# The third expert stage's down product as three rounded products instead of one full-precision product

## The chip, the cores and the metric

The kernel runs on one core of one Trainium2 chip. The core has five engines, each with an instruction queue of its own: TensorE (PE: matrix products, and its weight loads, PEld), VectorE (DVE), ScalarE (ACT), GpSimd (POOL) and SyncE (SP), which here issues the DMAs. Queues are worked off in order; between engines only semaphores wait. The metric is the device time of one execution in microseconds; lower is better.

## The reference, cut to what matters

Eight blocks are added one after another to a token stream of 16 x 256 tokens of 128 features; ahead of each the stream is normalized. Four are mixers, four are expert blocks. The change is in the expert block of layer 2: every token goes to one of four experts, chosen from its position's score, and each expert is a two-layer net with relu, 128 to 512 to 128 features:

```python
x = x + _L2_ffn_ref(_layernorm(x), W1, b1, W2, b2, Wu, bu)
# per expert e:  h = relu(x @ W1[e] + b1[e]);  y = h @ W2[e] + b2[e]
# result: for each token its expert's y, scaled by the step weight (a mask of one row per expert)
```

Around it stand the mixer of layer 2 (attention with a short convolution) and the mixer of layer 3 (a recurrence over the sequence with exponentials), followed by a last expert block with gates.

## The kernel before, in words

Tokens are worked in 8 groups of 512. The function `flow` holds everything behind the first mixer as one long software pipeline. Its clock is the list of *chunks*: one chunk is one slice of 128 hidden units of one expert block for one group. The first expert stage has 33 chunks a group, the second 8, the third 16 (4 experts of 4 chunks), the fourth 8. In every engine's program a loop runs over the chunk numbers; ahead of each chunk it issues the *steps* due there (parts of mixers, normalization, routing), from the tables `MOE_STEPS` and `ATT_STEPS`; `Plan.place` turns a table's offset into a chunk number. No scheduler runs: order is what the tables say, and each engine waits on semaphores.

A chunk of the third stage before the change:

- TensorE, `gate_up`: three products of rounded numbers (high x high, low x high, high x low; `mm3`, L100 to L102) into bank `flow_G`.
- ScalarE, `activate` (L1394): relu with bias out of the bank into one of 8 buffers (`flow_a`, `flow_b`; `B_RING`).
- TensorE, `down_expert` (L1183), 5 chunks later (`DIRECT_LAG`): one full-precision product, which the trace shows as two passes, added into bank `ypsum` (experts 0 and 2) or `flow_U` (experts 1 and 3).
- After an expert's four chunks VectorE, `expert` (L1501): adds the bias, multiplies by the step mask, and adds to the running sum (L1508; the fourth one, L1514, writes `y_features`).

The first stage already has the other way, called *pairs* here: `rounded` (L1232, ScalarE) rounds the activation into `flow_ahi`, `rest` (L1878, GpSimd) subtracts to get the low part `flow_alo`, and the down product is `mm3` 3 chunks behind (`DOWN_LAG`), with rings of 4 buffers.

Between the chunks of a group g of the third stage run, for the group before: `y_turn` (L950, transposing `y_features`), the residual addition (L1464), normalization (L1471, L1481, on GpSimd L1839 and L1844 for the reciprocal root, then `xn_tokens` L1490), `x_turn` (L960), the high and low parts of the normalized stream (L1232, `xn_lo` L1519); and the mixer of layer 3: `project` and `receptance` (L100 to L102 into `flow_side`), VectorE's L1710 to L1724, GpSimd's `exponent` (L1856), ScalarE's exponentials (L1368), GpSimd's `products` (L1863, L1865), VectorE's `den` (L1730) and `num` (L1736), GpSimd's `numerator` (L1870, L1871), VectorE's quotient with a reciprocal (L1744 to L1756), then the routing of layer 3 (L1586 to L1669, many small operations).

SyncE loads the step masks as rows broadcast over the partitions into a tile of their own, `flow_step_masks`; the other masks go through a ring of 5 slots, `flow_mask`.

## Time and profile before

| what | value |
|---|---|
| runs timed | 1823.02, 1825.9, 1826.11 us; median 1825.9 us |
| the profiled execution | 1828.53 us, its span 1826.8 us, mean granted TensorE clock 0.958 |
| busy over the span | PE 90%, DVE 71%, ACT 48%, POOL 34% |
| third stage, first to last L1183 | 1274.9 to 1631.4 us |
| one steady group of it | 41.73 us: PE busy 36.12, DVE 33.58, ACT 17.89, POOL 9.48 |

A row of a timeline reads: start, length, engine, line, operation, what it writes and reads, how many; in brackets how long its engine stood idle before and who released it. In a chain of waits, a piece's length is the time by which it moves the end, which for overlapped matrix products is their spacing and not their full length.

### The profile page before, as it was taken

Reading aid. Unit: us, or ns where it says so; the run is one execution under the profiler, and the core shown is the slowest. Engines: PE = TensorE matmul, PEld = TensorE weight load, DVE = VectorE, ACT = ScalarE, POOL = GpSimd, SP = SyncE. Lnnn points to the kernel's source line nnn. Section 1 sums busy time; section 2 is a strip of 40 time slices with the busy share of each in tenths; the row PEclk is TensorE's granted clock in tenths of the full one; section 3 lists DMA queues with packets and bytes.
Section 4 is the critical chain, followed back from the end, with each engine's and each line's share of the span. In section 5 each row is a group of like instructions: output and inputs, shape, how many; then the busy total and the mean of one; then the engine's idle time right before and its main releaser. Section 6 shows DMA issues by size and latency. Waiting matters only on the chain.

```text
span 1826.8 us, 25144 instructions
## 1 busy us (share of the span) xinstructions
PE 1644.8 (90%) x7956; PEld 1252.6 (69%) x7956; DVE 1295.0 (71%) x3066; ACT 879.1 (48%) x1662; POOL 619.8 (34%) x609
## 2 busy tenths in 40 slices
PE   6989997699999999999999988989888888887899
PEld 6979997577777777776777655666555555555565
DVE  5552446687778787877777867877557788877865
ACT  3612414565555555555555555455534444452442
POOL 2940302355554545454545432221011222210100
PEclk9989977699999999999999999999999999989999
DMA  5002001486333333333334472231001000112233
GB/s 90 1 2 25 1 1 42 119 195 148 95 97 92 98 91 97 93 92 96 93 96 116 112 190 70 71 97 39 24 12 36 24 30 24 53 39 67 86 104 93
DMA packets 131636, 134.83 MB, mean 74 GB/s; under 512 B 57106, under 2 KB 75794, under 8 KB 131506
## 3 DMA queue, kind: packets, MB, share of 16 engines
q1 hardware_dynamic: 121360, 132.29, 27.5%
q10 hardware_dynamic: 10146, 0.94, 0.5%
q8 instruction: 65, 1.06, 0.2%
q14 instruction: 65, 0.53, 0.1%
HBM read 127.87 MB, written 5.31 MB: 73 GB/s over the span
## 4 chain that ended last, share of the span: by engine, by line
PE 42%; DVE 18%; issue 9%; ACT 7%; SPq 2%; DMA 2%; POOL 1%; DVEq 0%; POOLq 0%; ACTq 0%
PE flow_G L100 4%; PE flow_G L102 4%; PE flow_G L101 4%; PE ypsum L1202 3%; PE flow_U L100 2%; PE flow_U L101 2%; PE flow_U L102 2%; DVE flow_phi L1555 2%; PE ypsum L100 2%; PE ypsum L101 2%; DVE flow_a L1780 2%; PE ypsum L102 2%; PE flow_U L1183 2%; DVE flow_a L1786 2%; PE ypsum L1183 1%
## 5 line engine op out<-in xcount | busy, mean ns | idle before, releaser
L1878 POOL TENSOR_TENSOR flow_alo<-flow_a,flow_ahi 128x512 fp32r<-128x512 f32 x264 | 340.6, 1291 | 334.0 <-ACT flow_ahi L1232 333.3
L100 PE MATMUL flow_G<-xn_hi,flow_hi 128*128 128x512 f32 x520 | 280.1, 539 | 35.0 <-DVE flow_a L1780 23.5
L1780 DVE TENSOR_TENSOR flow_a<-flow_G,flow_mask 128x512 f32<-128x512 f32 x256 | 175.4, 685 | 125.8 <-ACT flow_G L1399 107.2
L1399 ACT ACTIVATE flow_G<-flow_G 128x512 f32<-128x512 f32 x256 | 149.0, 582 | 156.4 <-PE flow_G L102 156.0
L1232 ACT ACTIVATE flow_ahi<-flow_a 128x512 fp32r<-128x512 f32 x264 | 165.4, 627 | 100.3 <-DVE flow_a L1786 99.4
L1786 DVE TENSOR_TENSOR flow_a<-flow_U,flow_a 128x512 f32<-128x512 f32 x296 | 204.7, 692 | 9.9
L102 PE MATMUL flow_G<-xn_hi,flow_lo 128*128 128x512 f32 x520 | 209.3, 403 | 0.0
L101 PE MATMUL flow_G<-xn_lo,flow_hi 128*128 128x512 f32 x520 | 209.2, 402 | 0.0
L100 PEld LDWEIGHTS flow_G<-xn_hi,flow_hi 128*128 128x128 f32 x520 | 100.4, 193 | 104.9 <-issue 44.1
L100 PE MATMUL flow_U<-xn_hi,flow_hi 128*128 128x512 f32 x328 | 133.9, 408 | 10.6 <-DVE flow_a L1786 7.9
L101 PE MATMUL flow_U<-xn_lo,flow_hi 128*128 128x512 f32 x328 | 131.6, 401 | 0.0
L102 PE MATMUL flow_U<-xn_hi,flow_lo 128*128 128x512 f32 x328 | 131.2, 400 | 0.0
L101 PEld LDWEIGHTS flow_G<-xn_lo,flow_hi 128*128 128x128 f32 x520 | 100.6, 194 | 37.9 <-issue 29.3
L102 PEld LDWEIGHTS flow_G<-xn_hi,flow_lo 128*128 128x128 f32 x520 | 99.7, 192 | 24.2
L100 PE MATMUL ypsum<-flow_ahi,flow_hi 128*128 128x512 f32 x264 | 104.9, 397 | 1.6 <-ACT y_features L1232 1.6
L101 PE MATMUL ypsum<-flow_alo,flow_hi 128*128 128x512 f32 x264 | 104.5, 396 | 0.0
L102 PE MATMUL ypsum<-flow_ahi,flow_lo 128*128 128x512 f32 x264 | 103.4, 392 | 0.0
L1839 POOL TENSOR_TENSOR ln_var<-ln_moments,eps 128x4 f32<-128x4 f32 x48 | 10.2, 213 | 266.6 <-DVE ln_moments L1481 266.6
L1394 ACT ACTIVATE flow_a<-flow_G,ffn_b 128x512 f32<-128x512 f32 x64 | 43.8, 685 | 107.5 <-PE flow_G L102 107.5
L100 PEld LDWEIGHTS flow_U<-xn_hi,flow_hi 128*128 128x128 f32 x328 | 62.5, 191 | 38.0 <-DVE flow_a L1786 18.6
L1394 ACT ACTIVATE flow_b<-flow_G,ffn_b 128x512 f32<-128x512 f32 x64 | 43.8, 685 | 91.6 <-PE flow_G L102 91.5
L1490 DVE TENSOR_SCALAR xn_tokens<-x,ln_moments,ln_rstd 128x128 f32<-128x128 f32 x192 | 75.8, 457 | 12.8 <-POOL ln_rstd L1844 12.1
(559 smaller groups left out, 3917.0 us busy)
## 6 DMA issues: line engine op xcount, KB each, us to landing
flow_mask<-mask_rows_top SPq DMA_DIRECT2D x512, 128.0 KB, 3.1
flow_mask<-mask_rows_top SPq DMA_DIRECT2D x64, 256.0 KB, 3.5
flow_mask<-mask_rows_zone SPq DMA_DIRECT2D x64, 256.0 KB, 3.2
flow_step_masks<-mask_rows_steps SPq DMA_DIRECT2D x32, 256.0 KB, 3.2
x<-in_L_attn_x SPq DMA_DIRECT2D x8, 256.0 KB, 5.4
flow_raw<-in_L_ffn_expert_gate_k SPq DMA_DIRECT2D x16, 128.0 KB, 3.9
flow_raw<-in_L_ffn_expert_up_k SPq DMA_DIRECT2D x16, 128.0 KB, 3.8
flow_raw<-in_L_ffn_expert_down_k SPq DMA_DIRECT2D x16, 128.0 KB, 4.3
```

Source lines behind the costliest of these rows:

```text
L100: pe.matmul(out, w_hi, x_hi, start=start, stop=False)
L101: pe.matmul(out, w_hi, x_lo, start=False, stop=False)
L102: return pe.matmul(out, w_lo, x_hi, start=False, stop=stop)
L1183: pe.matmul(out[:, :], h.moe.raw[:, h.n_down, c, :], b_tile(at)[:, :], start=(c % 4 == 0), stop=(c % 4 == 3)).then_inc(ev["down_done"], 1)
L1202: pe.matmul(k.ypsum[:, :], h.moe.raw[:, h.n_down, c, :], b_tile(at)[:, :], start=(c == 0), stop=(c == h.chunks - 1)).then_inc(ev["down_don ...
L1232: copy = lambda out, src: act.activation(out, src, ACT.Copy)
L1394: act.activation(b_tile(at)[:, :], gate, how, **kw).then_inc(ev["r_done"], 1)
L1399: act.activation(gate, gate, ACT.Silu).then_inc(ev["r_done"], 1)
L1490: last = dve.tensor_scalar(k.xn[:, j, :], x_tile(g, j), k.moments[:, j, 0:1], k.rstd[:, j:j + 1], ALU.subtract, ALU.mult)
L1780: dve.tensor_tensor(out, G[at % 2].psum[:, :], weight, ALU.mult).then_inc(ev["t_done"], 1)
L1786: dve.tensor_tensor(out, U[at % 2].psum[:, :], out, ALU.mult).then_inc(ev["a_done"], 1)
L1878: pool.tensor_tensor(alo[i][:, :], acts[i][:, :], ahi[i][:, :].bitcast(F32), ALU.subtract)\
```

## The change: what it does

For the third stage (`kind == "relu"`): the activation goes to the 4 buffers `flow_a`; ScalarE rounds it one chunk later; GpSimd makes the low part; the down product is `mm3` 3 chunks behind. The down weights are split into high and low parts like the others (their space held the step masks, which now go into slots 0, 1, 3 and 4 of the mask ring; the fourth stage's first masks wait until the step masks there are used up). VectorE's steps `expert` move: from 6 chunks behind an expert's last chunk to 4 to 6.

```diff
+        self.paired = index == 0 or self.kind == "relu"
...
+        if (kind, l, g, off) == ("moe", 1, GROUPS - 1, 3):
+            off -= 1
...
-                    out += [(self.hosts[2].at(g, 4 * e + 3) + DIRECT_LAG + 1, "expert", "moe", g, e) for e in range(4)]
+                    out += [(self.hosts[2].at(g, 4 * e + 3) + DOWN_LAG + (3 if e == 3 and g < GROUPS - 1 else 1 if g < 2 or e == 3 else 2), "expert", "moe", g, e)
+                            for e in range(4)]
...
-        mask2 = k.at("flow_step_masks", [P, 4, GROUP], F32, hi_at + (C + 8) * P * 4)
+        mask2 = (0, 1, 3, 4)
...
         def wait_slot(eng, at):
-            eng.wait_ge(ev["down_done"], at - B_RING + 1 if at >= first + B_RING else first - A_RING + at % A_RING + 1)
+            pairs = hosts[2].first + A_RING <= at < hosts[3].first + A_RING
+            lag = A_RING if pairs else B_RING
+            eng.wait_ge(ev["down_done"], at - lag + 1 if at >= first + B_RING else first - A_RING + at % A_RING + 1)
 
         def expert_bank(g, e):
-            return B3 if g and e % 2 and (g, e) != (GROUPS - 1, 3) else Y
+            return B3 if g and e % 2 and (g, e) not in ((1, 1), (GROUPS - 1, 3)) else Y
 
         def b_tile(at):
-            return B[(at - first) % B_RING]
+            return acts[at % A_RING] if plan.chunk[at][0].paired else B[(at - first) % B_RING]
...
-                    wait_filled(pe, at)
+                    i = at % A_RING
+                    pe.wait_ge(ev["ahi_done"], plan.pair[at])
+                    pe.wait_ge(ev["alo_done"], plan.pair[at])
...
-                    pe.matmul(out[:, :], h.moe.raw[:, h.n_down, c, :], b_tile(at)[:, :],
-                              start=(c % 4 == 0), stop=(c % 4 == 3)).then_inc(ev["down_done"], 1)
+                    mm3(pe, out[:, :], h.moe.hi[:, h.n_down, c, :], h.moe.lo[:, h.n_down, c, :], ahi[i][:, :], alo[i][:, :],
+                        start=(c % 4 == 0), stop=(c % 4 == 3)).then_inc(ev["down_done"], 1)
...
-                downs = [(at + (DIRECT_LAG if h.direct else DOWN_LAG), at) for at, (h, _, _) in enumerate(plan.chunk)]
+                downs = [(at + (DOWN_LAG if h.paired else DIRECT_LAG), at) for at, (h, _, _) in enumerate(plan.chunk)]
...
-                    if at and at - 1 < first:
+                    if at and at - 1 < plan.end and plan.chunk[at - 1][0].paired:
                         rounded(at - 1)
...
-                    if at and at - 1 < first:
+                    if at and at - 1 < plan.end and plan.chunk[at - 1][0].paired:
                         rest(at - 1)
...
+                    if h == 3 and m % MASK_RING in mask2 and m - MASK_RING < plan.mask_no[3, 0, 0]:
+                        sp.wait_ge(ev["expert"], 4 * (GROUPS - 1) + mask2.index(m % MASK_RING) + 1)
```

In the order of instructions this shows as follows (lines of the changed file stand 7 to 10 higher: L1888 there is L1878 before). GpSimd in a steady group, `flow_at_args` being `exponent`, the next two lines `products`, the two after `numerator`, `ln_var` and `ln_rstd` the reciprocal root; before:

```order
L1856 TENSOR_TENSOR flow_at_args<-flow_at_peak,flow_at_most 128x512
L1863 TENSOR_TENSOR flow_at_sv<-flow_at_args,flow_at_values 128x512
L1865 TENSOR_TENSOR flow_at_ov<-flow_at_args,flow_at_values 128x512
L1870 TENSOR_TENSOR flow_at_sv<-flow_at_args,flow_at_num 128x512
L1871 TENSOR_TENSOR flow_at_sv<-flow_at_sv,flow_at_ov 128x512
L1839 TENSOR_TENSOR ln_var<-ln_moments,eps 128x4
L1844 TENSOR_TENSOR ln_rstd<-ln_var,half_neg 128x4
```

The same place on GpSimd after the change:

```order
L1888 TENSOR_TENSOR flow_alo_3981<-flow_a,flow_ahi 128x512
L1866 TENSOR_TENSOR flow_at_args<-flow_at_peak,flow_at_most 128x512
L1888 TENSOR_TENSOR flow_alo_3978<-flow_a,flow_ahi 128x512
L1888 TENSOR_TENSOR flow_alo_3979<-flow_a,flow_ahi 128x512
L1873 TENSOR_TENSOR flow_at_sv<-flow_at_args,flow_at_values 128x512
L1875 TENSOR_TENSOR flow_at_ov<-flow_at_args,flow_at_values 128x512
L1888 TENSOR_TENSOR flow_alo_3980<-flow_a,flow_ahi 128x512
L1888 TENSOR_TENSOR flow_alo_3981<-flow_a,flow_ahi 128x512
L1888 TENSOR_TENSOR flow_alo_3978<-flow_a,flow_ahi 128x512
L1880 TENSOR_TENSOR flow_at_sv<-flow_at_args,flow_at_num 128x512
L1881 TENSOR_TENSOR flow_at_sv<-flow_at_sv,flow_at_ov 128x512
L1888 TENSOR_TENSOR flow_alo_3979<-flow_a,flow_ahi 128x512
```

One low part stands ahead of `exponent`, two between it and `products`, three between those and `numerator`.

VectorE in a steady group, from the end of the routing (`flow_weights`) over the residual addition to the low part of the normalized stream, `xn_lo`; before:

```order
L1598 TENSOR_TENSOR flow_weights<-flow_selected,flow_inverse_weight 128x32
L1464 TENSOR_TENSOR x<-x,flow_side 128x512
L1469 MEMSET tick_norm 128x1
L1471 BN_STATS ln_stats<-x 128x6 x4
L1519 TENSOR_TENSOR xn_lo<-turn,xn_hi 128x2x256
L1501 SCALAR_TENSOR_TENSOR flow_expert_part<-flow_U,ffn_b,flow_step_masks 128x512
L1508 TENSOR_TENSOR flow_experts_sum<-flow_experts_sum,flow_expert_part 128x512
L1479 MEMSET tick_norm 128x1
```

The same place on VectorE after the change:

```order
L1608 TENSOR_TENSOR flow_weights<-flow_selected,flow_inverse_weight 128x32
L1511 SCALAR_TENSOR_TENSOR flow_expert_part<-flow_U,ffn_b,flow_mask 128x512
L1518 TENSOR_TENSOR flow_experts_sum<-flow_experts_sum,flow_expert_part 128x512
L1474 TENSOR_TENSOR x<-x,flow_side 128x512
L1479 MEMSET tick_norm 128x1
L1481 BN_STATS ln_stats<-x 128x6 x4
L1529 TENSOR_TENSOR xn_lo<-turn,xn_hi 128x2x256
L1489 MEMSET tick_norm 128x1
```

The pair of expert 1 has moved from behind `xn_lo` to ahead of the residual addition.

ScalarE around the mixer's exponentials (`flow_at_args`); before:

```order
L1394 ACTIVATE flow_a<-flow_G,ffn_b 128x512
L1232 ACTIVATE xn_hi<-flow_side 128x2x256
L1394 ACTIVATE flow_a<-flow_G,ffn_b 128x512
L1368 ACT_TABLE_LOAD
L1368 ACTIVATE flow_at_args<-flow_at_args 128x2048
L1394 ACTIVATE flow_a<-flow_G,ffn_b 128x512
```

The same place on ScalarE after the change:

```order
L1401 ACTIVATE flow_a<-flow_G,ffn_b 128x512
L1239 ACTIVATE flow_ahi<-flow_a 128x512
L1239 ACTIVATE xn_hi<-flow_side 128x2x256
L1401 ACTIVATE flow_a<-flow_G,ffn_b 128x512
L1239 ACTIVATE flow_ahi<-flow_a 128x512
L1375 ACT_TABLE_LOAD
L1375 ACTIVATE flow_at_args<-flow_at_args 128x2048
L1401 ACTIVATE flow_a<-flow_G,ffn_b 128x512
```

Behind every relu now stands the rounding of the chunk before.

## Rows read from the trace of the kernel before

**Rows 1.** Busy time in one steady group: us, then busy and count by engine.
```profile
core 0: us, PE busy (x) PEld busy (x) DVE busy (x) ACT busy (x) POOL busy (x), PEclk, DMA share, GB/s
1454.13:1495.86 41.73, 36.12 (x135) 23.73 (x135) 33.58 (x80) 17.89 (x27) 9.48 (x9) 0.92 0.08 28
```
**Rows 2.** The chain of waits in that group, two chunks: start, us, what.
```profile
1453.90 0.23 PE flow_G L102
1454.13 0.86 PE flow_U L1183 x2
...
1455.68 0.86 PE flow_U L1183 x2
```
**Rows 3.** Timeline of TensorE, the same group.
```profile
1470.05 1.02 PE L1183 MATMUL flow_U<-flow_b,flow_raw_late 128*128 128x512 f32 x2
1476.15 1.12 PE L960 MATMUL turn<-ident,xn_tokens 128*128 128x128 f32 x4 [5.08 <-DVE xn_tokens L1490]
...
1483.89 0.79 PE L100 MATMUL flow_side<-xn_hi,flow_consts 128*128 128x512 f32 x1
...
1493.89 0.40 PE L102 MATMUL flow_G<-xn_hi,flow_lo 128*128 128x512 f32 x1
```
**Rows 4.** Timeline of VectorE, the same group.
```profile
1456.69 2.31 DVE L1730 TENSOR_TENSOR_SCAN flow_at_den<-flow_at_args 128x256 f32<-128x256 f32 x2 [1.15 <-ACT flow_at_args L1368]
1461.05 0.75 DVE L1501 SCALAR_TENSOR_TENSOR flow_expert_part<-flow_U,ffn_b,flow_step_masks 128x512 f32<-128x512 f32 x1 [2.06 <-PE flow_U L1183]
1461.84 0.69 DVE L1514 TENSOR_TENSOR y_features<-flow_experts_sum,flow_expert_part 128x512 f32<-128x512 f32 x1
...
1463.96 1.11 DVE L1643 TENSOR_SCALAR flow_zone_parts<-flow_affinity 128x32 f32<-128x32 f32 x1
...
1474.99 1.10 DVE L1490 TENSOR_SCALAR xn_tokens<-x,ln_moments,ln_rstd 128x128 f32<-128x128 f32 x4
...
1482.85 0.67 DVE L1519 TENSOR_TENSOR xn_lo<-turn,xn_hi 128x512 fp32r<-128x512 f32 x1
```
**Rows 5.** Timeline of GpSimd, the same group.
```profile
1456.79 1.66 POOL L1863 TENSOR_TENSOR flow_at_sv<-flow_at_args,flow_at_values 128x512 f32<-128x512 f32 x1 [7.44 <-issue]
...
1463.86 1.18 POOL L1870 TENSOR_TENSOR flow_at_sv<-flow_at_args,flow_at_num 128x512 f32<-128x512 f32 x1 [3.79 <-DVE flow_at_num L1736]
```
**Rows 6.** Timeline of ScalarE, the same group.
```profile
1496.48 1.90 ACT L1368 ACTIVATE flow_at_args<-flow_at_args 128x2048 f32<-128x2048 f32 x1
```
**Rows 7.** The page's costliest groups: busy, mean ns of one | idle before, releaser.
```profile
L1878 POOL TENSOR_TENSOR flow_alo<-flow_a,flow_ahi 128x512 fp32r<-128x512 f32 x264 | 340.6, 1291 | 334.0 <-ACT flow_ahi L1232 333.3
L1232 ACT ACTIVATE flow_ahi<-flow_a 128x512 fp32r<-128x512 f32 x264 | 165.4, 627 | 100.3 <-DVE flow_a L1786 99.4
```
**Rows 8.** Groups of VectorE and GpSimd by form, 470 to 1000 us (first stage).
```profile
L1490 DVE TENSOR_SCALAR xn_tokens<-x,ln_moments,ln_rstd 128x128 f32<-128x128 f32 x44 | 24.8, 622 | 0.6
L1544 DVE SCALAR_TENSOR_TENSOR flow_ang<-flow_turns,flow_ang 128x256 f32<-128x256 f32 x6 | 8.4, 1402 | 0.2
...
L1878 POOL TENSOR_TENSOR flow_alo<-flow_a,flow_ahi 128x512 fp32r<-128x512 f32 x195 | 251.4, 1291 | 252.0 <-ACT flow_ahi L1232 251.3
```
**Rows 9.** Single lines over the whole span: ns min/median/max, first and last start.
```profile
L1490 DVE TENSOR_SCALAR xn_tokens<-x,ln_moments,ln_rstd x192: 332/341/1354, 443.0 to 1731.1; 128x128 f32<-128x128 f32 x192
L1544 DVE SCALAR_TENSOR_TENSOR flow_ang<-flow_turns,flow_ang x8: 426/1402/1404, 472.0 to 1105.2; 128x256 f32<-128x256 f32 x8
L1643 DVE TENSOR_SCALAR flow_zone_parts<-flow_affinity x8: 182/1108/1116, 1422.3 to 1756.6; 128x32 f32<-128x32 f32 x8
```
**Rows 10.** Timeline around 799 us (first stage): VectorE and GpSimd.
```profile
799.49 3.08 DVE L1490 TENSOR_SCALAR xn_tokens<-x,ln_moments,ln_rstd 128x128 f32<-128x128 f32 x4
799.42 2.55 POOL L1878 TENSOR_TENSOR flow_alo<-flow_a,flow_ahi 128x512 fp32r<-128x512 f32 x2
```
**Rows 11.** Groups by form, 1275 to 1632 us (third stage).
```profile
L1736 DVE TENSOR_TENSOR_SCAN flow_at_num<-flow_at_args,flow_at_sv 128x256 f32<-128x256 f32 x12 | 7.6, 676 | 0.0
```
**Rows 12.** Landing time of the step masks' DMAs.
```profile
DMA to landing us min/median/max: 3.0/3.2/4.8
```

More of the change, by code:

```diff
@@ L625, in __init__ @@
         self.hosts, self.chunk, self.counted, self.up = [], [], [], []
-        self.relu, self.fused = [], []
+        self.relu, self.fused, self.pair = [], [], []
         for i, moe in enumerate(moes):
@@ L635, in __init__ @@
                     self.relu.append((self.relu[-1] if self.relu else 0) + (not host.fused(c)))
+                    self.pair.append((self.pair[-1] if self.pair else 0) + host.paired)
                     self.fused.append((self.fused[-1] if self.fused else 0) + host.fused(c))
@@ L892, in wait_filled @@
                 eng.wait_ge(ev["a_done"], plan.up[at])
-            elif plan.chunk[at][0].kind == "relu":
-                eng.wait_ge(ev["r_done"], plan.relu[at])
             else:
@@ L1243, in split @@
                     act.wait_ge(ev[f"in{h}"], 16 * len(moe.sources))
-                    n = len(moe.sources) - 1
+                    n = len(moe.sources) - (h != 2)
                     copy(moe.hi[:, 0:n, c, :], moe.raw[:, 0:n, c, :]).then_inc(ev["hi_split"], 1)
@@ L1406, in rounded @@
                     i = at % A_RING
-                    act.wait_ge(ev["a_done"], at + 1)
+                    if plan.chunk[at][0].kind == "relu":
+                        act.wait_ge(ev["r_done"], plan.relu[at])
+                    else:
+                        act.wait_ge(ev["a_done"], at + 1)
                     if at >= A_RING:
@@ L1455, in split @@
                     dve.wait_ge(ev["hi_split"], split_of[h] + c + 1)
-                    n = len(moe.sources) - 1
+                    n = len(moe.sources) - (h != 2)
                     dve.tensor_tensor(moe.lo[:, 0:n, c, :], moe.raw[:, 0:n, c, :], moe.hi[:, 0:n, c, :].bitcast(F32), ALU.subtract)\
@@ L1501, in expert @@
                     dve.scalar_tensor_tensor(out=(part if e else mixed)[:, :], in0=expert_bank(g, e).psum[:, :],
-                                             scalar=k.b2[:, e:e + 1], in1=mask2[:, e, :], op0=ALU.add, op1=ALU.mult)\
+                                             scalar=k.b2[:, e:e + 1], in1=mask[:, mask2[e], :], op0=ALU.add, op1=ALU.mult)\
                        .then_inc(ev["expert"], 1)
@@ L1876, in rest @@
                     i = at % A_RING
-                    pool.wait_ge(ev["ahi_done"], at + 1)
+                    pool.wait_ge(ev["ahi_done"], plan.pair[at])
                     pool.tensor_tensor(alo[i][:, :], acts[i][:, :], ahi[i][:, :].bitcast(F32), ALU.subtract)\
@@ L1942, in load_step_mask @@
                     sp.wait_ge(k.mask_out[g], 16 * 3)
-                    sp.wait_ge(ev["expert"], 4 * (g - 1) + e + 1) if g else sp.wait_ge(ev["down_done"], hosts[0].end)
+                    if g:
+                        sp.wait_ge(ev["expert"], 4 * (g - 1) + e + 1)
+                    else:
+                        wait_weighted(sp, hosts[2].first - MASK_RING + mask2[e])
                     src = bass.AP(k.mask_rows["steps"].tensor, e * TOKENS + g * GROUP, [[0, P], [1, GROUP]])
-                    sp.dma_start(mask2[:, e, :], src).then_inc(mask2_in[e], 16)
+                    sp.dma_start(mask[:, mask2[e], :], src).then_inc(mask2_in[e], 16)
                 def after(load):
```

## The prediction

> **What bounds the kernel now.** I read first the busy time of one steady group, then the chain of waits through it, then the timeline of each engine over it. The third stage repeats every 41.73 us, and no engine fills that time: TensorE is busy for 36.12, VectorE for 33.58, ScalarE for 17.89, GpSimd for 9.48 [rows 1]. What sets the period is a loop of two stretches. Stretch A belongs to VectorE: from the last expert's L1501 (1461.05) to the end of `xn_tokens` (1474.99 + 1.10 = 1476.1), 15.1 us without a gap worth naming [rows 4]. TensorE stands still for the last 5.08 us of it, since `x_turn` needs `xn_tokens` [rows 3]. Stretch B belongs mostly to TensorE: from `x_turn` at 1476.15 over `project` (7.74 us later, at 1483.89) and the chunks behind it to the next group's L1501, 41.73 - 15.1 = 26.6 us. Within B the handover to VectorE is tight in two places: `xn_lo` ends at 1483.52 and `project` starts 0.37 later [rows 3, 4]; and L1501 waits 2.06 us for the down product, `den` (L1730) having ended at 1459.0 [rows 4].
>
> How often: `num` (L1736) has 12 scans in the stage, two a group, so six groups have the full loop [rows 11]. The groups before them carry the mixer of layer 2 instead.
>
> The sum is made against the profiled execution, 1828.5 us; the median of the runs is 1825.9, so 2.6 comes off at the end.
>
> **The change, part by part.**
>
> *TensorE.* A full-precision down product moves the chain by 0.86 us, a rounded product by 0.23 [rows 2]; three are 0.70. That is -0.16 a chunk and -20.5 us over 128 chunks if every chunk counted. In stretch A TensorE waits at the end anyway, so what it gains there only lengthens its 5.08 us of standing. Between `x_turn` (ahead of chunk 11) and chunk 17, with which the mixer's exponentials are released, six down products lie: -1.0 us a group.
>
> *Down three chunks behind instead of five.* The last down product of a group comes two chunks earlier, so the 2.06 us for which L1501 waits go: -2.1. Next late there is `den`.
>
> *Expert 1's pair ahead of `xn_lo`.* L1501 and L1508 are 0.75 and 0.69 us (L1514, of the same form, stands in [rows 4]), so `xn_lo` comes 1.44 later, at 8.8 us after `x_turn` in place of 7.37; TensorE, three shorter chunks on, would be there at 7.3. `project` moves from 7.74 to 8.8: +1.1. Chunk 11's low part now lies on GpSimd at that time; a collision (below) may add 1.0, and I count half: +0.5.
>
> *Two more stations on the way to the exponentials.* ScalarE's L1368 waits for `exponent`, which now stands behind a chunk's low part, which stands behind that chunk's rounding, which stands behind the next chunk's relu. From chunk 16's gate on: relu 0.69, rounding 0.63, low part 1.29, `exponent` 1.29 [rows 5, 7], about 4.1 with the handovers. Before, L1368 started 2.2 us after that gate (L102 of 1493.89, 0.23 later its successor, to 1496.48) [rows 3, 6]: +1.9. While it waits, it holds the relu behind it, so TensorE stalls too; that lies in stretch A.
>
> *Collisions of VectorE and GpSimd.* L1643 takes 1.11 us where it took 0.18 at best, exactly while GpSimd's L1870 runs (1463.86 to 1465.04) [rows 4, 5, 9]. `den` shows 2.31 for two scans beside `products` in place of twice 0.68 (`num`, [rows 11]). In the first stage, where GpSimd makes a low part every chunk, four L1490 took 3.08 us beside two low parts in place of 4 x 0.34 [rows 9, 10]. So an operation of VectorE that reads SBUF twice, or a plain tensor_scalar, is held up by some 0.95 us when a GpSimd operation is in hand. The first stage gives a rate: L1490 44 x (0.622 - 0.341) = 12.4, L1544 6 x 0.98 = 5.9, together 18 us for 195 low parts, 0.09 each [rows 8, 9]; these are two of the lines concerned, and I take 0.2 with the others. The third stage now gets 16 low parts a group, about eight of them in stretch A, which is rich in such operations (L1514, L1736, L1642 to L1646, L1744 to L1747, L1756, L1490). At 0.2 that is +1.6; if GpSimd is never without work there and each of five more operations is met, 5 x 0.95 = +4.8. I take +2.5, nearer the measured rate. In B, `products` move away from `den`: -1.0.
>
> *`products` late.* They stand behind two low parts, the second of which waits for the relu that L1368 held up: L1368's end + 0.57 + 0.6 + 1.29 + 1.27 = 3.7. VectorE comes to `num` after `den` 1.35, L1501 0.79, L1514 0.7 = 2.85: +0.9 in A.
>
> Per steady group: B -1.0 - 2.1 + 1.6 + 1.9 - 1.0 = -0.6; A +0.9 + 2.5 = +3.4; together +2.8, six times +16.8. Bounds: B from -4.1 (both delays covered) to +1.8 (two collisions, `den` met as before), A from -1.9 (today's two collisions gone too) to +5.7.
>
> *The first groups.* Two groups without the layer 3 loop: 32 x -0.16 = -5.1 at most; ScalarE's and GpSimd's queues give some back. I take -2, bounds -5 and +4.
>
> *The rest.* Splitting 16 chunks of down weights more costs ScalarE and VectorE some 0.1 us each, beside second-stage work: 0, at most +2. The fourth stage's mask for chunk 4 can start only after the last expert's step, one chunk ahead of its use, and lands 3.2 us later [rows 12]: +1, bounds 0 and +3. The other mask slots are freed at least four chunks ahead: 0.
>
> Sum: 16.8 - 2 + 0 + 1 = +15.8, hence 1828.5 + 15.8 - 2.6 = 1841.7, say 1842 us.
>
> The rule for such collisions has a page of the Trainium skill, "SBUF — State Buffer", section "Who interferes with whom": one port pair is shared by VectorE and GpSimd, it is locked for a whole instruction, and whoever issues second is held until the first has ended. By that rule a GpSimd queue that never runs dry meets every two-input operation of VectorE, which is the third rival below, with its time. The 1.11 us of L1643 [rows 4] agree with it; that the first stage pays only 0.09 to 0.2 a low part [rows 8] shows how often a queue with gaps gets past it.
>
> **The rivals.**
>
> 1. *The cover holds; the kernel gets faster.* GpSimd is busy 9.48 of 41.73 us and ScalarE 17.89 [rows 1]; 16 low parts add 20.7 and 16 roundings 10.0, so both still fit, and VectorE loses waits of 2.06 and 1.15 [rows 4]. If the exponentials are not delayed and collisions stay as many as now, a group is -1.0 - 2.1 + 1.1 = -2.0; six of them -12, the first groups -4, the mask +1: -15, 1811 us. Against it: GpSimd's order, where three operations of the mixer stand behind low parts. It decides from the point where `exponent` is ready by the time ScalarE gets to L1368.
> 2. *A wash.* Stretch B gains 2.5 and A loses as much; the first groups and the mask leave -1: 1825 us. It needs a coincidence.
> 3. *Every meeting is paid.* GpSimd runs without a gap through stretch A: A +5.7, B +0.8, six times +6.5 = +39, first groups 0, rest +2: 1828.5 + 41 - 2.6 = 1867 us. For it: two of four L1490 were held in [rows 10] as soon as two low parts stood back to back. Against it: when VectorE falls behind, TensorE soon has no gate to issue and GpSimd's queue runs dry.
>
> **How the numbers follow.** Forecast 0.46, rival 3 0.15, rival 2 0.09, rival 1 0.30. A measurement tells from no change what is over about 0.2%, 3.7 us. Slower takes the forecast and rival 3: 0.61; faster rival 1: 0.30; the same the wash: 0.09. The forecast's own range is 1831 to 1853. The range for 8 in 10 reaches past rival 1 to 1809, leaving half a tenth or somewhat more below, and to rival 3 at 1868, leaving as much above.
>
> **What would show it.** In the profile after: three products of 0.23 in the chain in place of 0.86; the standing of TensorE ahead of `x_turn` longer than 5.08 us in spite of shorter chunks (its clock falls there as now); stretch A near 18.5 us and B near 26; a steady group near 44.5; more than 0.18 for L1643 and more than 1.1 for four L1490 in most groups; `exponent` starting behind a low part and ScalarE waiting at L1368; `num` waiting for GpSimd. Wrong I would be if L1368 starts as early as now after its gate, or if VectorE's busy time in a group stays near 33.6 us: then the period falls under 40 and rival 1 holds.

## The result: 2.9% slower, and the profile after

The changed kernel takes 1877.7 us (median of 4 runs, 1874.45 to 1887.36), the kernel before 1826.0 beside it: ratio 1.029, 95% interval 1.0268 to 1.0312. The forecast had the direction; its size was a third of the measured one, +16 us against +52, and the time lies above the stated range. The profiled execution took 1878.42 us, its span 1876.7, and was set against the 1826.8 of before.

Where the time went is read best from the starts of `x_turn` (L960 before, L965 after), one a group. In the third stage their distances were 57.4, 41.9, 39.1, four times 41.7, 54.5 us; they are now 48.2, 53.7, 48.7, 49.9, 49.7, 49.9, 53.7, 54.5. So one group became 9.2 us shorter, six became 57.8 longer, the rest adds 1.3: the span's 49.9. (The rest is a sum of unlike parts: the changed execution is 6.1 us earlier at the first `x_turn`, a point that lies between 436 and 446 us over all profiles here, and loses 2.1 ahead of the third stage, 4.4 in the distance before the first one listed and 0.8 behind the last `x_turn`.)

One steady group, as the windows view gives it (us, then busy time and count of PE, PEld, DVE, ACT, POOL, granted clock, DMA share, GB/s); it answers to [rows 1]:

```profile
1497.05:1546.77 49.72, 37.83 (x151) 28.20 (x151) 39.38 (x80) 26.12 (x43) 30.12 (x25) 0.88 0.07 22
```

No engine is full. GpSimd has gone from 9.48 to 30.12 us, ScalarE from 17.89 to 26.12, near the forecast's 30 and 28; VectorE executes the same 80 operations as before and takes 5.8 us more for them. Groups of VectorE by form over six groups (1375 to 1650 us) show which; the columns behind the count are busy time, mean ns of one, and idle time before with its main releaser:

```profile
L1746 DVE TENSOR_TENSOR_SCAN flow_at_num<-flow_at_args,flow_at_sv 128x256 f32<-128x256 f32 x12 | 19.1, 1627 | 5.9 <-POOL flow_at_sv L1873 5.9
L1754 DVE TENSOR_TENSOR flow_at_most<-flow_at_args,flow_at_den 128x512 f32<-128x512 f32 x6 | 9.2, 1539 | 0.0
L1766 DVE TENSOR_TENSOR flow_at_out<-flow_at_sv,flow_at_rneg 128x512 f32<-128x512 f32 x6 | 9.2, 1525 | 0.2
L1524 DVE TENSOR_TENSOR y_features<-flow_experts_sum,flow_expert_part 128x512 f32<-128x512 f32 x6 | 6.1, 1010 | 0.2
L1652 DVE TENSOR_SCALAR flow_zone_parts<-flow_affinity 128x32 f32<-128x32 f32 x5 | 5.4, 1079 | 0.2
L1474 DVE TENSOR_TENSOR x<-x,turn 128x512 f32<-128x512 f32 x6 | 4.1, 682 | 0.0
```

The scan `num` was 676 ns [rows 11] and is 1627; L1524 was 0.69 [rows 4] and is 1.01; an operation of 128x32, 0.18 at best [rows 9], is 1.08. L1474, which adds a bank of PSUM to one tile, stays at 0.68. The timelines of VectorE and of GpSimd in one stretch A (from `y_features` to `x_turn`):

```profile
1475.26 1.02 DVE L1524 TENSOR_TENSOR y_features<-flow_experts_sum,flow_expert_part 128x512 f32<-128x512 f32 x1
1477.47 3.35 DVE L1746 TENSOR_TENSOR_SCAN flow_at_num<-flow_at_args,flow_at_sv 128x256 f32<-128x256 f32 x2 [1.19 <-POOL flow_at_sv L1873]
1480.85 1.08 DVE L1652 TENSOR_SCALAR flow_zone_parts<-flow_affinity 128x32 f32<-128x32 f32 x1
1481.96 1.19 DVE L1653 TENSOR_SCALAR flow_zone_parts<-flow_affinity 128x32 f32<-128x32 f32 x1
1483.19 1.12 DVE L1654 SCALAR_TENSOR_TENSOR flow_zone_parts<-flow_affinity,flow_zone_parts 128x32 f32<-128x32 f32 x1
1484.34 0.19 DVE L1656 SCALAR_TENSOR_TENSOR flow_zone_parts<-flow_zone_parts 128x32 f32<-128x32 f32 x1
...
1485.96 1.54 DVE L1754 TENSOR_TENSOR flow_at_most<-flow_at_args,flow_at_den 128x512 f32<-128x512 f32 x1
...
1488.27 1.66 DVE L1757 SCALAR_TENSOR_TENSOR flow_at_most<-flow_at_rneg,flow_at_most 128x512 f32<-128x512 f32 x1
...
1490.89 3.34 DVE L1761 RECIPROCAL flow_at_rneg<-flow_at_most 128x512 f32<-128x512 f32 x1
1494.27 1.70 DVE L1766 TENSOR_TENSOR flow_at_out<-flow_at_sv,flow_at_rneg 128x512 f32<-128x512 f32 x1
1495.89 1.11 DVE L1500 TENSOR_SCALAR xn_tokens<-x,ln_moments,ln_rstd 128x128 f32<-128x128 f32 x4
```

```profile
1477.40 1.26 POOL L1875 TENSOR_TENSOR flow_at_ov<-flow_at_args,flow_at_values 128x512 f32<-128x512 f32 x1
1478.73 4.38 POOL L1888 TENSOR_TENSOR flow_alo<-flow_a,flow_ahi 128x512 fp32r<-128x512 f32 x3
1483.07 1.19 POOL L1880 TENSOR_TENSOR flow_at_sv<-flow_at_args,flow_at_num 128x512 f32<-128x512 f32 x1
1484.34 1.37 POOL L1881 TENSOR_TENSOR flow_at_sv<-flow_at_sv,flow_at_ov 128x512 f32<-128x512 f32 x1
1485.65 1.31 POOL L1888 TENSOR_TENSOR flow_alo<-flow_a,flow_ahi 128x512 fp32r<-128x512 f32 x1
1487.97 1.41 POOL L1888 TENSOR_TENSOR flow_alo<-flow_a,flow_ahi 128x512 fp32r<-128x512 f32 x1 [1.01 <-ACT flow_ahi L1239]
...
1491.69 3.73 POOL L1888 TENSOR_TENSOR flow_alo<-flow_a,flow_ahi 128x512 fp32r<-128x512 f32 x3
```

The same operations of VectorE before, beside those of [rows 4]:

```profile
1462.44 1.27 DVE L1736 TENSOR_TENSOR_SCAN flow_at_num<-flow_at_args,flow_at_sv 128x256 f32<-128x256 f32 x2
1463.75 0.18 DVE L1642 TENSOR_SCALAR flow_zone_parts<-flow_affinity 128x32 f32<-128x32 f32 x1
1465.11 0.19 DVE L1644 SCALAR_TENSOR_TENSOR flow_zone_parts<-flow_affinity,flow_zone_parts 128x32 f32<-128x32 f32 x1
1465.33 1.15 DVE L1646 SCALAR_TENSOR_TENSOR flow_zone_parts<-flow_zone_parts 128x32 f32<-128x32 f32 x1
1467.90 0.67 DVE L1744 TENSOR_TENSOR flow_at_most<-flow_at_args,flow_at_den 128x512 f32<-128x512 f32 x1
1469.34 0.69 DVE L1747 SCALAR_TENSOR_TENSOR flow_at_most<-flow_at_rneg,flow_at_most 128x512 f32<-128x512 f32 x1
1473.72 0.69 DVE L1756 TENSOR_TENSOR flow_at_out<-flow_at_sv,flow_at_rneg 128x512 f32<-128x512 f32 x1
```

In this stretch GpSimd is busy for 17.9 of 21.8 us, before for 3.7 of 14.3. It works without a gap from 1474.4 to 1487.0: a low part, `products` (the first of them not shown), three low parts that piled up behind them, the numerator, and one more low part; then follow low parts from 1487.97 and from 1491.69, which L1757 and L1766 meet. Of the eleven operations of VectorE here that read SBUF twice or are small tensor_scalar ones, nine pay, eight of them about 1 us each and L1524 0.33; L1656 and L1755 (0.69) are spared in this group. Before, two paid: L1643 [rows 4] and L1646. Line by line the stretch has lost: `num` 2.08, L1524 0.33, L1652 0.90, L1653 0.08, L1654 0.93, L1754 0.87, L1757 0.97, L1766 1.01, minus 0.96 that L1656 gains: 6.2 us. With the 1.19 of waiting ahead of `num` this makes 7.4; from the start of `y_features` to `x_turn` it is 21.8 us, before 14.3.

For what follows, each steady group is cut at three points: `y_features`, `x_turn`, and the mixer's exponentials (L1368 before, L1375 after). The cuts are starts in the timelines; where groups alternate both values stand. The first column of numbers is the median of the runs; each ratio is against runs of the kernel before beside it, so ratios compare better than medians. A here begins 0.8 us later than in the prediction, with L1524 and not with L1511 ahead of it.

| kernel | us | ratio to before (95%) | group | A: y to x_turn | x_turn to exponentials | exponentials to y |
|---|---|---|---|---|---|---|
| before | 1826.0 | 1 | 41.7 | 14.3 | 20.3 | 7.1 |
| changed | 1877.7 | 1.029 (1.0268 to 1.0312) | 49.8 | 21.8 | 24.1 | 4.0 |
| e1 fp32 down | 1818.6 | 0.9968 (0.9952 to 0.9984) | 41.3 | 14.8 | 21.6 | 4.9 |
| e2 two products | 1819.0 | 0.9966 (0.9955 to 0.9978) | 41.9 | 14.8 | 22.2 | 4.9 |
| e3 idle low part | 1872.6 | 1.0257 (1.0238 to 1.0276) | 49.9 | 21.8 | 24.2 | 3.9 |
| e4 low part on VectorE | 1884.1 | 1.0325 (1.0308 to 1.0341) | 51.2 | 22.2 | 21.6 | 7.4 |
| e5 chunks 4 to 10 | 1847.8 | 1.011 (1.0089 to 1.013) | 46.1 | 17.6 | 23.7 | 4.9 |
| e6 chunks 11 to 3 | 1850.9 | 1.0135 (1.012 to 1.015) | 46.4 | 18.9 | 23.6 | 3.9 |
| e7 e1, new order | 1837.6 | 1.0059 (1.0043 to 1.0075) | 44.1 | 11.7 | 27.5 | 4.9 |
| e8 changed, new order | 1914.6 | 1.0484 (1.0466 to 1.0501) | 56.1 | 20.9 | 31.4 | 3.9 |
| e9 e1, pair 1 late | 1816.2 | 0.9962 (0.9948 to 0.9975) | 41.4 | 14.8 | 21.6 | 4.9 |
| e10 not 1 to 4 | 1854.4 | 1.0172 (1.0148 to 1.0195) | 45.8, 49.5 | 16.6 | 24.3, 28.2 | 4.9 |
| e11 only 1 to 4 | 1839.2 | 1.0084 (1.006 to 1.0109) | 44.5 | 18.9, 20.1 | 21.7 | 3.8 |
| e12 before, bank | 1819.9 | 0.9976 (0.9958 to 0.9994) | 41.8 | 14.3 | 20.3 | 7.1 |
| e13 e1, both late | 1813.4 | 0.9932 (0.9916 to 0.9949) | 40.0 | 14.8 | 20.3 | 4.9 |
| e14 changed, both late | 1869.9 | 1.0246 (1.0228 to 1.0265) | 48.2 | 21.8 | 22.5 | 3.9 |

### The profile page after: what moved, and what is told of

Same layout as the page of the kernel before. It is cut to its first block, busy times and chain, and to the rows that moved or that the text cites. A ratio compares the mean times of both kernels' runs of the same rounds, so it can differ in the third digit from the quotient of the medians.

```text
span 1876.7 us, 25880 instructions
## 1 busy us (share of the span) xinstructions
PE 1648.8 (88%) x8084; PEld 1283.5 (68%) x8084; DVE 1344.7 (72%) x3066; ACT 947.2 (50%) x1790; POOL 789.0 (42%) x737
## 4 chain that ended last, share of the span: by engine, by line
PE 38%; DVE 22%; issue 8%; ACT 7%; POOL 3%; DMA 2%; SPq 1%; DVEq 0%; POOLq 0%; ACTq 0%
PE flow_G L100 4%; PE flow_G L102 3%; PE flow_G L101 3%; PE ypsum L1209 3%; PE flow_U L100 2%; PE flow_U L101 2%; PE flow_U L102 2%; PE ypsum L100 2%; PE ypsum L101 2%; PE ypsum L102 2%; DVE flow_phi L1565 2%; DVE flow_a L1790 2%; DVE flow_a L1796 2%; POOL flow_alo L1888 2%; DVE xn_tokens L1500 1%
## 5 line engine op out<-in xcount | busy, mean ns | idle before, releaser
L1888 POOL TENSOR_TENSOR flow_alo<-flow_a,flow_ahi 128x512 fp32r<-128x512 f32 x392 | 510.8, 1307 | 501.8 <-ACT flow_ahi L1239 500.0
L1239 ACT ACTIVATE flow_ahi<-flow_a 128x512 fp32r<-128x512 f32 x392 | 245.7, 627 | 101.9 <-DVE flow_a L1796 100.0
L100 PE MATMUL flow_G<-xn_hi,flow_hi 128*128 128x512 f32 x520 | 258.6, 497 | 34.4 <-DVE flow_a L1790 22.6
L1401 ACT ACTIVATE flow_a<-flow_G,ffn_b 128x512 f32<-128x512 f32 x128 | 87.9, 686 | 187.5 <-PE flow_G L102 185.9
L100 PE MATMUL ypsum<-flow_ahi,flow_hi 128*128 128x512 f32 x344 | 140.2, 408 | 24.8 <-POOL flow_alo L1888 16.3
L101 PE MATMUL ypsum<-flow_alo,flow_hi 128*128 128x512 f32 x344 | 138.0, 401 | 0.0
L102 PE MATMUL ypsum<-flow_ahi,flow_lo 128*128 128x512 f32 x344 | 136.6, 397 | 0.0
L100 PEld LDWEIGHTS ypsum<-flow_ahi,flow_hi 128*128 128x128 f32 x344 | 66.4, 193 | 52.5 <-ACT flow_ahi L1239 19.5
L1500 DVE TENSOR_SCALAR xn_tokens<-x,ln_moments,ln_rstd 128x128 f32<-128x128 f32 x192 | 79.9, 479 | 17.9 <-POOL ln_rstd L1854 17.1
L1401 ACT ACTIVATE flow_a<-flow_G 128x512 f32<-128x512 f32 x48 | 28.7, 598 | 100.3 <-PE flow_G L102 100.2
```

The costliest lines, as they stand in the source:

```text
L100: pe.matmul(out, w_hi, x_hi, start=start, stop=False)
L101: pe.matmul(out, w_hi, x_lo, start=False, stop=False)
L102: return pe.matmul(out, w_lo, x_hi, start=False, stop=stop)
L1239: copy = lambda out, src: act.activation(out, src, ACT.Copy)
L1401: act.activation(b_tile(at)[:, :], gate, how, **kw).then_inc(ev["r_done"], 1)
L1500: last = dve.tensor_scalar(k.xn[:, j, :], x_tile(g, j), k.moments[:, j, 0:1], k.rstd[:, j:j + 1], ALU.subtract, ALU.mult)
```

## The experiments

**e1, the down product back in full precision.** The split of the down weights goes too; all other parts of the change stay.

```diff
-                    pe.wait_ge(ev["ahi_done"], plan.pair[at])
-                    pe.wait_ge(ev["alo_done"], plan.pair[at])
+                    pe.wait_ge(ev["r_done"], plan.relu[at])
...
-                    mm3(pe, out[:, :], ... ahi[i][:, :], alo[i][:, :], ...)
+                    pe.matmul(out[:, :], h.moe.raw[:, h.n_down, c, :], b_tile(at)[:, :], ...)
...
-                    if at and at - 1 < plan.end and plan.chunk[at - 1][0].paired:
+                    if at and at - 1 < first:          # rounded, and rest
```

> The changed kernel with the down product of the third stage back in one full-precision product from relu's tile: no rounding on ScalarE, no low part on GpSimd. The new places of the experts' steps, the three chunks' lag and the masks in the mask ring stay. Collision theory (VectorE is held up in stretch A by the low parts on GpSimd; 6.2 us a group, and 1.2 of waiting for num): all of it goes, a steady group at 40.5 to 42 us in place of 49.8, 1820 to 1830 us. Queue theory (TensorE waits for the low part three chunks behind): the same time, since that wait goes too. Placement theory (the new places of the experts' steps, with the pair of expert 1 ahead of xn_lo, cost the time): a group stays near 48, 1865 us or more.

1818.6 us: 0.3% faster than before, and A is back at 14.8. So the placing of the steps and the mask ring do not cost these 52 us; the rounded products do. It does not yet tell a collision from a wait.

**e2 and e3, with and without the low part, nobody waiting for it.** e2 drops `rest` and the middle product of `mm3`; e3 drops the product and TensorE's wait alone, and guards the tile where it is written again:

```diff
-                    pe.wait_ge(ev["alo_done"], plan.pair[at])
...
+                        if hosts[2].first + A_RING <= at < hosts[3].first + A_RING:
+                            act.wait_ge(ev["alo_done"], plan.pair[at - A_RING])
```

> The changed kernel without the low part: GpSimd does not make it, and the down product is two rounded products in place of three (the term of the low part of the activation is left out). ScalarE's rounding stays. Collision and queue theory both: a steady group near 41 us, 1815 to 1828 us. A theory of ScalarE (16 roundings a group of 0.63 us hold up relu and the exponentials): a group stays at 45 us or more, 1845 us or more.

> As the run with two products, but GpSimd makes every low part as in the changed kernel, and no product uses it: TensorE never waits for it (relu waits for it four chunks later, before it writes the tile again). Collision theory: VectorE is held up as in the changed kernel, a steady group of 47 to 50 us, 1860 to 1877 us. Queue theory: TensorE's waits for the low part (35 us in the third stage) are gone, a group near 42, 1830 us.

Between the two lie GpSimd's subtraction and relu's wait for it (0.62 and 0.48 us in one group of e3): 1819.0 against 1872.6 us. Timeline of VectorE in e3, where `num` is L1748 and the first zone operation L1654, and of TensorE at its `x_turn`:

```profile
1468.16 3.37 DVE L1748 TENSOR_TENSOR_SCAN flow_at_num<-flow_at_args,flow_at_sv 128x256 f32<-128x256 f32 x2 [1.18 <-POOL flow_at_sv L1875]
1471.57 1.09 DVE L1654 TENSOR_SCALAR flow_zone_parts<-flow_affinity 128x32 f32<-128x32 f32 x1
...
1487.72 1.12 PE L965 MATMUL turn<-ident,xn_tokens 128*128 128x128 f32 x4 [8.84 <-DVE xn_tokens L1502]
```

To within 0.02 us VectorE's rows are the changed kernel's. The queue theory is out: in the changed kernel TensorE stands in A for low parts, 6.3 us in five pieces, and then 2.83 for `xn_tokens`; in e3 it stands for `xn_tokens` in one piece of 8.84, and a group takes 49.8 and 49.9. Of the whole time TensorE's waits and its third product can be the 5 us between 1872.6 and 1877.7 at most. ScalarE's 16 roundings, with two short products in place of one full-precision product (e2 against e1), cost 0.6 us a group and nothing in the time.

**e4, the low part on VectorE.**

```diff
+                    if first <= at - 2 < plan.end and plan.chunk[at - 2][0].paired:   # VectorE's loop
+                        i = (at - 2) % A_RING
+                        dve.wait_ge(ev["ahi_done"], plan.pair[at - 2])
+                        dve.tensor_tensor(alo[i][:, :], acts[i][:, :], ahi[i][:, :].bitcast(F32), ALU.subtract)...
```

> The changed kernel with the low part on VectorE, two chunks behind relu, in place of GpSimd; the output is whole. Collision theory: VectorE does 16 more operations of 0.69 us a group, some eight of them in stretch A (+5.5), and has only the two collisions that the kernel before has; A near 20.5, a group near 46.5, 1855 us, faster than the changed kernel though VectorE does more. Queue theory: the low part comes later than from GpSimd, behind VectorE's steps, so TensorE waits longer, 1880 us or more.

Slower, and by the wait that the queue theory had named for this run. VectorE's own stretch, from `y_features` at 1481.85 to the end of `xn_tokens` at 1498.58, is 16.7 us with four low parts in it, much shorter than the changed kernel's 21.7: making them costs it less than being held by them. But it is TensorE that is late then; timeline of TensorE:

```profile
1492.18 0.47 PE L100 MATMUL flow_U<-flow_ahi,flow_hi 128*128 128x512 f32 x1 [2.68 <-DVE flow_alo L1836]
1497.70 0.47 PE L100 MATMUL flow_U<-flow_ahi,flow_hi 128*128 128x512 f32 x1 [3.87 <-DVE flow_alo L1836]
1502.59 0.76 PE L100 MATMUL flow_U<-flow_ahi,flow_hi 128*128 128x512 f32 x1 [2.34 <-DVE flow_alo L1836]
```

The low part waits in VectorE's order behind the reciprocal and the routing, the down product behind it, and `x_turn`, behind that product, starts only at 1504.01. The collision theory's 1855 missed, since it left out that wait. So e4 shows what a low part costs on VectorE, and not that moving it there helps.

**e5 and e6, low parts in one half of the group.** Both use a set `PAIRED` of chunks: e5 (4 to 10), e6 (0 to 3 and 11 to 15).

```diff
+    def pairs(self, c):
+        return self.paired and (self.kind != "relu" or c in PAIRED)
...
+                    if h.pairs(c): ... mm3(...)          # as in the changed kernel
+                    else: ... pe.matmul(...)             # as in e1
```

> The changed kernel with rounding, low part and three products for chunks 4 to 10 of each group alone, those whose low parts come up while VectorE works through stretch A; the other nine chunks have one full-precision product as in the run with fp32 down. Collision theory, with the price where VectorE sets the pace: A stays near 22 us, a steady group at 47 to 49, 1855 to 1870 us. A theory of load (each low part costs the same, wherever it runs): 7/16 of the 54 us between the changed kernel and the fp32 run, so 1842 us.

> The counterpart: rounding, low part and three products for chunks 11 to 15 and 0 to 3 of each group alone, whose low parts come up in stretch B. Collision theory: A is as in the fp32 run (15 us), B is longer by the way of the exponentials behind a rounding and a low part (up to 3 us); a group at 41 to 43.5, 1818 to 1832 us. Theory of load: 9/16 of the 54 us, 1849 us.

By the times the theory of load comes out better (1842 and 1849 forecast, 1847.8 and 1850.9 measured); by A it does not: e6 has no low part for the chunks that I had put in A, and A is 4.1 us longer than e1's; e5 has seven, and A is only 2.8 longer. My assignment of chunks to stretches was wrong. Timelines of e6 (VectorE's `num` is L1757) and of e5:

```profile
1466.90 3.36 DVE L1757 TENSOR_TENSOR_SCAN flow_at_num<-flow_at_args,flow_at_sv 128x256 f32<-128x256 f32 x2 [1.18 <-POOL flow_at_sv L1884]
1468.18 3.15 POOL L1899 TENSOR_TENSOR flow_alo<-flow_a,flow_ahi 128x512 fp32r<-128x512 f32 x2
```

```profile
1466.22 1.26 DVE L1757 TENSOR_TENSOR_SCAN flow_at_num<-flow_at_args,flow_at_sv 128x256 f32<-128x256 f32 x2
1479.85 3.01 DVE L1511 TENSOR_SCALAR xn_tokens<-x,ln_moments,ln_rstd 128x128 f32<-128x128 f32 x4
```

In e6 low parts of chunks 1 to 3 are made in A, because they stand in GpSimd's queue around `products`; `num` meets them. In e5 `num` is free; two operations of the quotient (L1766 1.57, L1768 1.64) and `xn_tokens` (before 1.10) meet the later ones. So A is paid operation by operation. That 4.1 and 2.8 add up to the 7.0 of the changed kernel over e1 is partly luck, since the changed kernel does not meet `xn_tokens`. The collision theory's times, 1855 to 1870 and 1818 to 1832 us, missed in both runs.

**e10 and e11, chunks 1 to 4 off, and alone.** `PAIRED` is everything but 1 to 4 (e10), 1 to 4 alone (e11).

> The changed kernel with one full-precision product (no rounding, no low part) for chunks 1 to 4 of each group, three rounded products for the other twelve. Pile-up theory: what holds num and the zone operations are the low parts of chunks 1 to 4, which stand on GpSimd around products and the numerator (4.1 us of A in the run with nine chunks); without them A is near 17.6 as in the run with chunks 4 to 10, 1843 to 1852 us. Theory of load: 4/16 of the 55 us to the fp32 run come back, 1864 us.

> The counterpart: rounding, low part and three products for chunks 1 to 4 alone. Pile-up theory: A near 19 to 20 with four low parts a group, 1840 to 1850 us, as much as the run with nine. Theory of load: 4/16 of 55 us, 1832 us.

In A the pile-up theory holds: four low parts a group bring 4.1 to 5.3 us (e11), as many as the nine of e6; without them A is 16.6 (e10). The whole times lie between the theories (1839 between the 1832 of load and the 1840 to 1850 of the pile-up; 1854 between its 1843 to 1852 and the 1864 of load), because B moves too. In e11 it is 1.0 shorter than in e1, since the one low part ahead of `products` keeps these out of `den` (1.27 in place of 2.31). In e10 the exponentials come 24.3 us after `x_turn`, and in every second group 28.2; there TensorE waits 3.18 us for `xn_lo` in place of 1.59, and its granted clock over that stretch is 0.82 in place of 0.91.

**e7 and e8, another order of VectorE.** `xn_tokens` ahead of the reciprocal, of L1766 and of the next group's first expert; the routing behind `xn_lo`. e7 is e1 with this, e8 the changed kernel with it.

```diff
...
-                (22, "quotient_1"), (36, "choose_0"), (39.5, "choose"), (40.5, "choose_1"), (41.5, "choose_2")),
+                (23.5, "quotient_1"), (36, "choose_0"), (43.6, "choose"), (43.7, "choose_1"), (43.8, "choose_2")),
```

> The run with fp32 down, with VectorE's order around x_turn changed: the reciprocal and product of the quotient, the first expert of the next group and the choice of the routing go behind the normalization and behind xn_lo, so that xn_tokens does not stand behind them. If the loop is as the prediction has it (A ends with xn_tokens behind 4.8 us of other work of VectorE, and project waits for xn_lo behind 5.3 us of routing): x_turn comes 4 to 5 us earlier after the last expert, and some of it is given back in B; a group at 36.5 to 39, 1788 to 1805 us. If another wait takes its place at once (TensorE, busy for 36 of 41 us): a group at 40 to 41.5, 1812 to 1820 us.

> The changed kernel with the same new order of VectorE. Collision theory: the operations moved behind xn_tokens take three collisions (L1757 stays, L1766 goes) out of A: A near 16, B longer; a group at 43 to 46, 1830 to 1850 us, so still slower than the fp32 run with this order by 30 us or more. If the collisions cost only because these operations stood in A: level with the fp32 run in this order, within 10 us.

Both slower than without it, both forecasts missed. A did shrink by 3.1 us in e7, but the wait went elsewhere; timeline of TensorE in e7:

```profile
1467.01 0.66 PE L965 MATMUL turn<-ident,xn_tokens 128*128 128x128 f32 x4 [0.26 <-DVE xn_tokens L1499]
1471.66 1.35 PE L949 MATMUL flow_side<-flow_raw_consts,flow_at_out 128*128 128x128 f32 x8 [3.99 <-DVE flow_at_out L1765]
```

The mixer's output product stands right behind `x_turn` in TensorE's queue and needs the quotient: the operations in front of `xn_tokens` were not in the way of the loop, they were on it. In e8 `xn_tokens`, now ahead of the reciprocal, met GpSimd's low parts itself:

```profile
1503.56 4.01 DVE L1500 TENSOR_SCALAR xn_tokens<-x,ln_moments,ln_rstd 128x128 f32<-128x128 f32 x4 [1.41 <-POOL ln_rstd L1854]
```

It took 1.11 in the changed kernel.

**e12, the bank alone, in the kernel before.** One line of the change:

```diff
-            return B3 if g and e % 2 and (g, e) != (GROUPS - 1, 3) else Y
+            return B3 if g and e % 2 and (g, e) not in ((1, 1), (GROUPS - 1, 3)) else Y
```

> The kernel before with one edit of the change alone: expert 1 of group 1 adds up in bank Y in place of U's bank. In the kernel before its first down product waits 3.2 us for the mixer of layer 2 to leave that bank, and TensorE comes out of the wait at its lower clock; the period of that group is 57.4 us before and 48.2 to 49.4 in the changed kernel and the fp32 run. If the bank is the reason: 8 us less in that group, 1817 to 1819 us, about the whole gain of the fp32 run. If the lag of three chunks or the new places of the experts' steps are: no change, 1825 us.

This line alone gives 0.24% (0.06 to 0.48), most of the 0.32% that e1 gains. In the trace of before, TensorE in group 1:

```profile
1347.23 1.84 PE L1183 MATMUL flow_U<-flow_b,flow_raw_late 128*128 128x512 f32 x2 [3.20 <-DVE flow_at_att L1696]
1348.08 1.41 PE L100 MATMUL flow_side<-xn_hi,flow_consts 128*128 128x512 f32 x1
```

The row with the wait is gone in e12, and that group's period is 52.4 in place of 57.4: 5.0 us less, where the expectation had 8. The further 3.0 us that this group loses in e1 (49.4) were not taken apart.

**e9, e13 and e14, the experts' pairs.** In the changed kernel expert 1's pair stands ahead of `xn_lo`, expert 2's ahead of the mixer's arguments. e9 moves the first behind `xn_lo` in e1, e13 the second as well behind the arguments; e14 does both in the changed kernel.

```diff
-... + DOWN_LAG + (3 if e == 3 and g < GROUPS - 1 else 1 if g < 2 or e == 3 else 2), "expert", ...
+... + DOWN_LAG + (3.1 if e == 1 and g > 1 else 2.6 if e == 2 and g > 1 else 3 if e == 3 and g < GROUPS - 1 else ...
```

> The run with fp32 down, and expert 1's step (L1510 and L1517, 1.44 us) behind xn_lo again, as in the kernel before. There project waits 1.05 us for xn_lo; if that wait is on the loop, a steady group goes from 41.3 to 40.3 and the time to 1812 us. If the pair only moves in front of peaks, which project sets free, or the exponentials are held by TensorE's chunks anyway: no change, 1818 us.

In e9 `project` starts 7.4 us after `x_turn` in place of 8.8, and nothing follows: a group stays at 41.4. TensorE only waits later, at the next turn:

```profile
1484.24 0.63 PE L965 MATMUL flow_side<-ident,xn_tokens 128*128 128x128 f32 x4 [2.41 <-DVE flow_at_rneg L1733]
```

> The fp32 run with expert 1's pair behind xn_lo and, new, expert 2's pair (L1510 and L1517, 1.9 us) behind the mixer's arguments (L1727 to L1733) in place of in front of them. With expert 1's pair alone late, project came 1.4 us earlier and TensorE's turn of the mixer's tokens then waited 2.41 us for L1733 instead of 1.02. If that wait is what now sets the exponentials: they come 1.9 us sooner after x_turn (19.7 in place of 21.6), a steady group at 39.5 to 40, 1804 to 1810 us. If ScalarE's relu or TensorE's chunks hold them: no change, 1816 us.

> The changed kernel (rounding, low part on GpSimd, three products) with the same two edits. If the place of the two pairs cost the changed kernel the same as the fp32 run: 1.9 us a group in B, 1865 us. If B is held there by exponent behind rounding and low part, and the collisions fill what is gained: no change, 1877 us. By either, A stays near 22, so that nothing of the loss in A comes back.

With expert 2's pair out of the way the exponentials come 20.3 us after `x_turn`, the value of before, and a group takes 40.0. The windows view of one:

```profile
1469.31:1509.32 40.01, 36.60 (x134) 23.90 (x135) 33.16 (x80) 18.02 (x27) 9.48 (x9) 0.93 0.09 27
```

e13 is the fastest kernel of the study, 1813.4 us, ratio 0.9932 (0.9916 to 0.9949); the expectation had 1804 to 1810, and the exponentials at 19.7. Expert 2's pair late by itself was not run. In the changed kernel the same edit gives back 1.6 us a group and nothing of A.

## Why the prediction was wrong, step by step

- **Busy times of GpSimd and ScalarE, TensorE's standing: right, and no help.** TensorE stands for 9.1 us in A in place of 5.1, most of it for low parts; e3 shows that waiting for these costs a steady group nothing by itself.
- **Collisions in A, +2.5 taken: 6.2 measured. This is the step that failed.** The mechanism was the named one, the price of one meeting too (0.95 forecast; 0.87 to 1.04 for eight of the nine here); the count was wrong. Over six groups the forecast is 41 us short (16.8 against 57.8), and an estimated 22 of them (6 x 3.7) are this term. I took the count from the first stage as a rate per low part. There the commonest operations of VectorE read a bank of PSUM and one tile, and such are not held, as L1474 shows and as the profile's page of before has it:

```profile
L1780 DVE TENSOR_TENSOR flow_a<-flow_G,flow_mask 128x512 f32<-128x512 f32 x256 | 175.4, 685 | 125.8 <-ACT flow_G L1399 107.2
L1786 DVE TENSOR_TENSOR flow_a<-flow_U,flow_a 128x512 f32<-128x512 f32 x296 | 204.7, 692 | 9.9
```

So a rate over all low parts of that stage says how seldom VectorE does something there that can be met. What counts is the operations of VectorE that can be held while GpSimd works: in A there are eleven, and `xn_tokens`, which was spared here and not in e5 and e8; nine of the eleven are held, where two were before. The five more operations of my upper bound (+4.8) were a count of that kind, but it took `num` as one operation where it is two scans, and stood as a bound where it was the better estimate. Even the bound for A, +5.7, lies below the 7.5 measured.
- **"GpSimd's queue runs dry": wrong.** It was my reason against the third rival (1867 us, the nearest of the four cases). TensorE does run out of gates when VectorE is late (it stands for 8.84 us in e3), but the queue is filled beforehand: `products` wait for the exponentials, low parts 2 to 4 pile up behind them, the numerator behind `num`. e11 shows that the four low parts of this place alone cost A 4.1 to 5.3 us, as much as the nine of e6, three of which stand here.
- **`num` waiting for `products`, +0.9: 1.19. Right.**
- **Exponentials in B, forecast +2.5 net (project +1.6, rounding and low part +1.9, shorter products -1.0): 3.8 measured.** Rounding and shorter products together cost 0.6 (e2 over e1), the low part 2.0 (e3 over e2): 2.6 where the two terms had +0.9. What the shorter products give by themselves was not measured. Part of the 2.0 are collisions in B: L1518 takes 1.20 on average over its ten executions of these groups in place of 0.69. The rest of the 3.8, 1.3, comes from the places of the experts' pairs: late, both give it back (e13), expert 1's alone gives nothing (e9), so that the +1.1 that I put on it is not seen while expert 2's pair stands ahead of the mixer's arguments. That second move the prediction did not price.
- **From the exponentials to y, -2.1 and -1.0: -3.2 measured. Right**: L1511 no longer waits and `den` takes 1.27 for two scans in place of 2.31 [rows 4].

```profile
1473.31 1.27 DVE L1740 TENSOR_TENSOR_SCAN flow_at_den<-flow_at_args 128x256 f32<-128x256 f32 x2 [3.38 <-ACT flow_at_args L1375]
1474.49 0.73 DVE L1511 SCALAR_TENSOR_TENSOR flow_expert_part<-flow_U,ffn_b,flow_mask 128x512 f32<-128x512 f32 x1
```

- **The first groups, -2 (bounds -5 and +4): -9.2 for the group with the bank, +4.4 for the one before it.** The bank of expert (1, 1) stood in the diff and I did not look for what it waits on; alone it gives 5.0 (e12). The rest of the 9.2 and the 4.4 were not taken apart.
- **The fourth stage's mask, +1:** the time from the last `x_turn` to the end is 0.8 longer, which agrees; no run changes the mask alone.
- **Two of the six groups took 53.7 us, a cost that I had no step for.** In one, TensorE waits 3.21 us for `xn_lo`, which comes 1.26 us later after `x_turn` than in the steady group shown, behind L1608 (1.15 in place of 0.19) and L1518 (1.38 in place of 1.07), and its next products are slow (timeline, then the windows view, the clock in the third column from the end):

```profile
1603.56 0.39 PE L102 MATMUL ypsum<-flow_ahi,flow_lo 128*128 128x512 f32 x1
1607.16 0.80 PE L100 MATMUL flow_side<-xn_hi,flow_consts 128*128 128x512 f32 x1 [3.21 <-DVE xn_lo L1529]
1607.75 0.63 PE L101 MATMUL flow_side<-xn_lo,flow_consts 128*128 128x512 f32 x1
1607.30:1612.80 5.50, 5.50 (x13) 4.36 (x14) 3.25 (x9) 0.00 (x0) 1.21 (x2) 0.50 0.00 0
```

The granted clock is 0.50 for the next 5.5 us, the lower of its two levels; in the group before, with 1.39 us of waiting at this place, it was 1.00. The other is the first of the six; it is 4.3 us longer than before in A, 4.8 from `x_turn` to the exponentials and 2.7 from there to y, and I did not take it apart further.

The page that the prediction cited, "SBUF — State Buffer", section "Who interferes with whom" of the Trainium skill, also says that an operation of VectorE with at most one input in SBUF does not contend, outside the modes that use both ports; tensor_scalar is among those that it says can enter them. The traces agree: L1474 0.68 and the reciprocal L1761 3.34 (3.32 before), both beside work of GpSimd, and L1652, a tensor_scalar, held. That sentence would have warned against carrying the first stage's rate over.

## What to carry to other kernels

Before work is put on GpSimd, count in the timeline the operations of VectorE that read SBUF twice, and the tensor_scalar ones, that lie in the stretch where VectorE sets the pace; each can cost one GpSimd operation's wait, 1 us here, and a queue that piles up behind a wait meets nearly all of them. An idle share of an engine says nothing on that: GpSimd was free for 77% of the group before. When a change moves several things, price every move that the order shows, the small pairs too, and look first at what an edit of one line (a bank, a buffer) frees.
